# A transformer layer on eight cores: Wo and FFN in 128x32 column tiles beside attention, with row transposes by DMA

**Profile.** How to read it: one execution, slowest core, us unless ns; L and a number is a source line. 1 busy time by engine, 2 the same in 40 slices (tenths; PEclk the granted TensorE clock), 3 DMA queues, 4 the chain that set the end, 5 groups by cost and what they waited for, 6 DMA issues and landing times.

```text
span 1937.7 us, 35119 instructions; the slowest of 8 cores (1910.5 to 1937.7 us)
## 1 busy us (share of the span) xinstructions
PE 1603.8 (83%) x12306; PEld 598.9 (31%) x12346; DVE 1028.6 (53%) x1429; ACT 1352.3 (70%) x1452; POOL 222.5 (11%) x189
## 2 busy tenths in 40 slices
PE   4878797878747888898989798998997998976886
PEld 2434342222212223333323232332332333323443
DVE  4446443589688644545545635536636445456442
ACT  2445464999949788787888877878887787743332
POOL 2333451111111000000000000000000000001000
PEclk9889898999979999999999999999998999988888
DMA  9867757997968211111232101124111111030000
GB/s 204 240 205 223 214 156 234 278 286 229 220 203 255 98 47 47 58 47 58 71 121 78 73 22 61 41 86 141 53 47 58 47 58 58 1 98 12 12 12 22
DMA packets 73734, 216.86 MB, mean 112 GB/s; under 512 B 6784, under 2 KB 35584, under 8 KB 65056
## 3 DMA queue, kind: packets, MB, share of 16 engines
q1 hardware_dynamic: 42032, 109.65, 17.4%
q0 software_dynamic: 23472, 75.60, 14.1%
q10 hardware_dynamic: 8064, 29.36, 5.1%
HBM read 191.63 MB, written 31.46 MB: 115 GB/s over the span
## 4 chain that ended last, share of the span: by engine, by line
PE 51%; DVE 13%; ACT 9%; DMA 6%; issue 6%; DVEq 6%; SPq 6%; POOL 1%; ACTq 1%; another core or an unknown queue 0%; POOLq 0%
PE PS L939 12%; PE PS L973 9%; PE PS L876 9%; PE PS L854 8%; ACT Et L1064 8%; SPq L271 5%; PE PS L886 3%; DVEq L1128 3%; DMA h<-w2T 2%; PE PS L910 2%; PE PS L624 2%; DVE wgt L1129 2%; PE PS L609 2%; DMA vscr<-vst 2%; DVE hm L1198 2%
## 5 line engine op out<-in xcount | busy, mean ns | idle before, releaser
L1064 ACT ACTIVATE Et<-PS,negG 128x1024 bf16<-128x1024 f32 x1024 | 1065.1, 1135 | 237.8 <-PE PS L857 201.2
L854 PE MATMUL PS<-Qp,Kp 64*128 64x512 bf16 x1024 | 364.5, 387 | 133.2 <-ACT Et L1064 116.3
L857 PE MATMUL PS<-Qp,Kp 64*128 64x512 bf16 x1024 | 371.9, 394 | 0.0
L876 PE MATMUL PS<-Et,Vp 128*32 128x512 bf16 x4096 | 322.9, 399 | 38.0 <-DVEq L1092 35.3
L939 PE MATMUL PS<-w1q,q1f 128*128 128x512 fp8e4 x1024 | 257.3, 390 | 28.3 <-DVE q1f L1244 28.3
L1250 DVE SCALAR_TENSOR_TENSOR h<-PS,c1o,b1b 128x512 f32<-128x512 f32 x128 | 95.7, 748 | 293.4 <-PE PS L939 292.5
L973 PE MATMUL PS<-w2q,q2f 128*128 128x512 fp8e4 x1024 | 240.4, 384 | 1.9 <-ACT q2f L1079 1.6
L854 PEld LDWEIGHTS PS<-Qp,Kp 64*128 64x128 bf16 x1024 | 90.7, 93 | 443.1 <-issue 432.3
L886 PE MATMUL PS<-Et,ones_b 128*32 128x512 bf16 x2048 | 201.5, 394 | 0.0
L624 PE MATMUL PS<-wv_b,zT 128*128 128x512 bf16 x499 | 127.6, 400 | 28.0 <-ACT vst L498 22.8
L939 PEld LDWEIGHTS PS<-w1q,q1f 128*128 128x128 bf16 x1024 | 89.1, 99 | 180.7 <-issue 101.5
(11 more groups left out here) (129 smaller groups left out, 1556.7 us busy)
## 6 DMA issues: line engine op xcount, KB each, us to landing
h<-w2T POOLq DMA_DIRECT2D x64, 512.0 KB, 5.7
Kp<-kscr SPq DMA_DIRECT2D x31, 1024.0 KB, 5.2
Vp<-vscr SPq DMA_DIRECT2D x31, 1024.0 KB, 6.3
w1a<-w1T ACTq DMA_DIRECT2D x32, 512.0 KB, 6.5
h<-w1T POOLq DMA_DIRECT2D x32, 512.0 KB, 5.4
xs<-x_tm ACTq DMA_DIRECT2D x24, 512.0 KB, 6.2
kscr<-kcs SPq DMA_DIRECT2D x64, 128.0 KB
vscr<-vst SPq DMA_DIRECT2D x64, 128.0 KB, 5.5
```

The costliest lines, as they stand in the source:

```text
L854: e.matmul(Sp[it % 2][:, 0:512], K[0:64, j * 128:(j + 1) * 128], Q[0:64, :], start=True, stop=True, tile_position=(0, 0), skip_group_check ...
L857: e.matmul(Sp[it % 2][:, 512:1024], K[64:128, j * 128:(j + 1) * 128], Q[64:128, :], start=True, stop=True, tile_position=(64, 0), skip_gro ...
L876: e.matmul(cV[32 * r:32 * r + 32, :], Vp[b % 2][:, j, 32 * r:32 * r + 32], E[:, 512 * (r // 2):512 * (r // 2) + 512], start=(j == 0), stop ...
L1064: e.activation(Et[it % NE][:], Sp[it % 2], AF.Exp, bias=negG[:, m:m + 1], scale=SCALE).then_inc(SM["aEX"], 1)
```

**Starting point.**

| | before |
|---|---|
| median of 3 runs | 1931.25 us (1930.99 to 1937.96) |
| profiled execution, its own time | 1939.82 us |
| its span on the slowest core (core 6) | 1937.7 us |
| spans of the eight cores | 1910.5 to 1937.7 us |
| TensorE busy | 1603.8 us (83%) |
| ScalarE busy | 1352.3 us (70%) |
| VectorE busy | 1028.6 us (53%) |
| GpSimd busy | 222.5 us (11%) |

**Computes.**

```python
def bitlinear(x, w, b):
    xq = act_quant(rmsnorm(x))       # per row: round(x * 127 / max|x|), scaled back
    wq = weight_quant(w)             # round(w / mean|w|) in -1, 0, 1, scaled back
    return jnp.einsum('bsd,fd->bsf', xq, wq) + b

def attn(x):
    q, k, v = heads(x @ Wq.T), heads(x @ Wk.T), heads(x @ Wv.T)
    q = q * cos - jnp.roll(q, 1, axis=-1) * sin
    k = k * cos - jnp.roll(k, 1, axis=-1) * sin
    a = softmax(einsum('bhqd,bhkd->bhqk', q, k) / 8)
    return einsum('bhqk,bhkd->bhqd', a, v).merge_heads() @ Wo.T

x = x + attn(layernorm(x))
x = x + bitlinear(gelu(bitlinear(layernorm(x), w1, b1)), w2, b2)
```

**Modification.** In the three attention blocks with side work, every Wo and FFN product of 128 rows becomes four products of 32 columns each of the array (`product`); from row tile 12 (`LATE`) on, it stays one of 128. In these blocks the rows are quantised into bf16 and transposed by DMA from SBUF to SBUF (`flip1`, `flip2`), not by TensorE. A new plan (`Plan`) places the products: 5.0 a step, with 3.6 moved from the third step of a head pair to the second. The first row tile of a block is normalised ahead of the other three. In the last stage `h`, `q2s` and `q2f` have a second set, in memory that attention has left, and the order there interleaves neighbouring row tiles. In the first attention block, values and sums alternate between banks 4, 5 and 6, 7, and a step's products stand in another order. In the first stage the store buffers go from 6 to 9 (keys, queries) and from 2 to 3 (values).

```diff
+NKC = 9
+NVS = 3
...
-RATE = 5.2
-TR_COST = 0.6
+RATE = 5.0
+SHIFT = 3.6
+TR_COST = 0.4
...
+    def share(self, step):
+
+        return RATE + {1: SHIFT, 2: -SHIFT}.get(step % (NKT // 2), 0.0)
...
+        for t in range(t0 + 1, t0 + 4):
+            self.wo(t)
+        self.ln[(fb, 1)] = self.step + 1
         for t in range(t0, t0 + 4):
...
+            self.rows_in(t, 0, 8)
             g = self.step + 1
             self.gelu[t], self.rms[t] = g, g + 6
             self.not_before(g)
             if t:
                 self.free = BURST
...
+                self.rows_out(t - 1)
+            self.not_before(g + 10)
...
+    def last_block(self):
...
+        for t in range(t0, NTT):
+            self.rows_in(t, 0, 4)
+            if t > t0:
+                self.turn(t - 1)
+            self.rows_in(t, 4, 8)
+            if t + 1 < NTT:
+                self.new_slot("t1", t + 1, 0, 8, TR_COST)
+            self.rows_out(t - 1)
+        self.turn(NTT - 1)
...
-        cV = bank(4)
-        cD = bank(5)
+
+        def cV(b):
+            return bank(6 if b < NP and b % 2 else 4)
+
+        def cD(b):
+            return bank(7 if b < NP and b % 2 else 5)
...
+        hk = [Kp[i].ap().bitcast(F32) for i in range(2)]
+        qe = [Et[i].ap().bitcast(F16) for i in (4, 5)]
...
+        def q2t(t):
+            return Vp[0] if spare(t) else q2f
...
+            def flip1(t):
+                e.wait_ge(SM["vQ1"], t + 1)
+                if t:
+                    e.wait_ge(SM["pX"], SLOT[("f1", t - 1, 7)] + 1)
+                e.dma_start_transpose(q1f[:], q1b).then_inc(SM["dT1"], 16)
+
+            def flip2(t, q):
+                e.wait_ge(SM["vQ2"], 4 * t + q + 1)
+                if t and q == 0:
+                    e.wait_ge(SM["pX"], SLOT[("f2", t - 1, 1)] + 1)
+                e.dma_start_transpose(q2f[:, 8 * q:8 * q + 8, :], q2b[q % 2]
+                                      ).then_inc(DT2[q % 2], 16)
...
+                for t in range(LATE):
+                    if p == PLAN.gelu[t] and t % 4 < 3:
+                        flip1(t + 1)
+                    if p == PLAN.rms[t]:
+                        flip2(t, 0)
+                        flip2(t, 1)
+                    if p == PLAN.rms[t] + 2:
+                        flip2(t, 2)
+                        flip2(t, 3)
...
+            def product(t, out, rows, w, start, stop):
+
+                if t >= LATE:
+                    return e.matmul(out, rows, w, start=start, stop=stop,
+                                    skip_group_check=True)
+                for r in range(4):
+                    mm = e.matmul(out[32 * r:32 * r + 32, :],
+                                  rows[:, 32 * r:32 * r + 32], w,
+                                  start=start, stop=stop,
+                                  tile_position=(0, 32 * r),
+                                  skip_group_check=True)
+                return mm
...
             def ffn2(t, hf):
                 if hf == 0:
-                    e.wait_ge(*DONE[SLOT[("t2", t, 3)]])
+                    if t >= LATE:
+                        e.wait_ge(*DONE[SLOT[("t2", t, 3)]])
+                    else:
+                        e.wait_ge(DT2[0], 32 * (t + 1))
+                        e.wait_ge(DT2[1], 32 * (t + 1))
...
             def quant2(t, q):
                 e.drain()
...
+                r = e.tensor_scalar(q2row(t, q), hs(t, q * 1024, 1024),
+                                    s2c[:, 0:1], RND, ALU.mult, ALU.add)
+                if t < LATE:
+                    e.drain()
+                    r = e.tensor_scalar(q2b[q % 2], q2row(t, q), RND, None,
+                                        ALU.subtract)
+                r.then_inc(SM["vQ2"], 1)
```

More of the change, by code:

```diff
@@ L46, in __init__ @@
         self.slot_step = {}
[L47 to L48 removed]
+        self.ops = [0] * NSTEP
+        self.burst = [0] * NSTEP
         self.ln, self.gelu, self.rms = {}, {}, {}
+        self.step, self.credit, self.free = STEPS, 0.0, 0
         for fb in range(NQB):
             self.one_block(fb)
[L52 to L53 removed]
+        self.rows_out(NTT - 1)
+    def share(self, step):
+        return RATE + {1: SHIFT, 2: -SHIFT}.get(step % (NKT // 2), 0.0)
     def new_slot(self, kind, t, i, n, cost):
         self.slot[(kind, t, i)] = len(self.slot)
[L57 removed]
+        if self.step < NSTEP:
             for _ in range(n):
@@ L92, in one_block @@
                 self.free = BURST
[L93 to L98, removed]
+                self.rows_out(t - 1)
+            self.not_before(g + 10)
+        assert self.rms[t0 + 3] + 3 < (fb + 2) * STEPS, self.rms
+    def last_block(self):
+        t0 = NTT - 4
+        self.new_slot("t1", t0, 0, 8, TR_COST)
+        for t in range(t0 + 1, NTT):
+            self.wo(t)
+        for t in range(t0, NTT):
[7 more added lines that the diff above has]
+        self.turn(NTT - 1)
 PLAN = Plan()
@@ L224, in build_nc @@
         XSEM = [SM[f"dXa{i}"] for i in range(8)]
-        KSEM = [SM[f"dKS{i}"] for i in range(6)]
+        KSEM = [SM[f"dKS{i}"] for i in range(NKC)]
         ASEM = [SM[f"dA{i}"] for i in range(4)]
-        VSEM = [SM["dVS0"], SM["dVS1"]]
+        VSEM = [SM[f"dVS{i}"] for i in range(NVS)]
         KQ = []
@@ L758, in build_nc, with spare, hs, q2row @@
                 DONE[k] = (SM["vX"], k + 1 - n_act)
+        hk = [Kp[i].ap().bitcast(F32) for i in range(2)]
+        qe = [Et[i].ap().bitcast(F16) for i in (4, 5)]
+        def spare(t):
+            return t in TAIL and t % 2 == 1
+        def hs(t, lo, n):
+            if spare(t):
+                return hk[lo // 2048][:, lo % 2048:lo % 2048 + n]
+            return h[:, lo:lo + n]
+        def q2row(t, q):
+            if t in TAIL and q >= 2:
+                return qe[q - 2]
+            return q2s[q % 2][:]
+        def q2t(t):
+            return Vp[0] if spare(t) else q2f
+        q1b = q1s.ap().bitcast(BF16)
+        q2b = [x.ap().bitcast(BF16) for x in q2s]
+        DT2 = [SM["dT2a"], SM["dT2b"]]
+        LATE = TAIL[0]
         def xbank(k):
@@ L783, in load_wo @@
                             ).then_inc(SM["dWO"], 16)
-            load_kvq(1)
[L786 to L795, removed]
+            def flip1(t):
[9 more added lines that the diff above has]
+                                      ).then_inc(DT2[q % 2], 16)
+            load_kvq(1)
+            for p in range(NSTEP):
+                b, s = divmod(p, NKT // 2)
+                if s == 0 and 1 <= b < NBLK - 1:
+                    load_kvq(b + 1)
+                    if b == 1:
+                        e.dma_start(out=b1b[:], in_=b1r.partition_broadcast(128)
+                                    ).then_inc(SM["dB"], 16)
+                        e.dma_start(out=b2b[:], in_=b2r.partition_broadcast(128)
+                                    ).then_inc(SM["dB"], 16)
+                if p == STEPS - 1:
+                    load_wo(0)
+                if p == PLAN.ln[(p // STEPS - 1, 0)] if p >= STEPS else False:
+                    flip1(4 * (p // STEPS - 1))
+                for t in range(LATE):
[7 more added lines that the diff above has]
+                        flip2(t, 3)
+                    if p == PLAN.rms[t] + 3 and t % 4 == 3:
+                        load_wo(t // 4 + 1)
         @block.gpsimd
@@ L905, in side @@
                         t = 4 * fb + w
[L906 to L948, removed]
-                        if t:
[L950 to L958, removed]
-                                    q2s[q % 2][:, c * 128:(c + 1) * 128],
-                                    eye_h[:])
-                                if c == 7:
-                                    mm.then_inc(SM["pX"], 1)
-                                yield
@@ new lines, in side @@
+                        yield from heads(t)
+                        if t == LATE:
+                            yield from turn1(t)
+                    if fb == NQB - 1:
+                        break
+                    for t in range(4 * fb, 4 * fb + 4):
+                        yield from ffn1(t, 0, 8)
+                        if t:
+                            for hf in range(2):
+                                yield from ffn2(t - 1, hf)
+                for t in TAIL:
+                    yield from ffn1(t, 0, 4)
+                    if t > LATE:
+                        yield from turn2(t - 1)
+                    yield from ffn1(t, 4, 8)
+                    if t + 1 < NTT:
+                        yield from turn1(t + 1)
+                    for hf in range(2):
+                        yield from ffn2(t - 1, hf)
@@ new lines, in heads @@
+            def heads(t):
+                w = t % 4
+                for hf in range(2):
+                    k = SLOT[("wo", t, hf)]
+                    wait_slot(k)
+                    for m in range(NP):
+                        mm = product(
+                            t, xbank(k), ctx[:, m, w * 128:(w + 1) * 128],
+                            wo_v[:, m * 1024 + hf * 512:
```

(109 more changed lines are left out.)

252 lines of the change are left out of this document (125 added, 127 removed), and 4 rows, old and new, of the table SEMS.

**Predicted.** TensorE was taken to bound the three attention blocks with side work, 57% of the span. Gains of 99 us there, 25 in the last stage and 8 for banks and buffers make 132; less 13 for ScalarE gives 1812 us, range 1765 to 1880.

**Effect.** Faster: a run takes 4.8% less time than it did.

The kernel after takes 1845.32 us (median of 4 runs) against 1934.61 us before, measured beside it: a ratio of 0.9515, 95% interval 0.947 to 0.9561. Ratios and intervals here leave out runs in which one die ran at a lower granted clock; the profiled execution after took 1841.89 us.

What follows compares the result with a forecast made beforehand.

Steps and rivals of the forecast that it cites:

- 99: Three attention blocks with side work: 33 us less a block from array shape, transposes and hand-offs, 99 us in three.
- less 13: Given back from the summed gains for ScalarE, which then leaves little slack: 13 us.
- The switch of array shape: Attention blocks with side work: column-tiled side products save one switch per step, 128 x 0.11 = 14 us a block.
- The transposes: Attention blocks with side work: 160 transposes leave TensorE, at 10.6 us for 128, saving 13 us a block.
- The hand-offs around them: Attention blocks with side work: of 38 us TensorE idle, 6 us counted for hand-offs around the transposes.
- The alternating banks and deeper buffers: Alternating banks in the first block and deeper buffers of the projection: 8 us allowed together.
- The last stage: Second set of tiles lets next row tile's work cover GELU, scales and transposes: 46 us idle shrinks by 25 us.
- The way to the other side: Column-tiled side product costs 0.31 us, not 0.24: 21 us slower a block, kernel 1961 us; chance of slower 0.09.

**Why the direction was right and the reasons only in part.**

The kernel takes 1845.3 us against 1934.6 us, ratio 0.9515 (0.947 to 0.9561). The forecast was 1812 us, 1765 to 1880: about 120 us less, of which some 89 came. The main cause of the outcome is not one thing. The last stage gives 34 us (217.6 to 183.6 us): its four hand-offs, from the products of one row tile to those of the next, took 43.8 us in sum and take 10.6 us now (core 2). Two runs on the kernel before show 15 us of the 34, by VectorE's order and GpSimd's addition; the rest is read from the traces. The third and fourth attention block give 20 us each, and the first two together 18 us. There TensorE got rid of row transposes, of the waits around them and of a switch of array shape; single runs show the first and the last to count, while the new plan of the products has no run of its own.

That the total fell into the range is in part luck: all stages but the last gave 61 us where 94 were forecast (99, the 8 for banks and buffers, less 13), the last stage 34 where 25 were.

- *The switch of array shape, read as 0.11 us a step and 14 us a block.* The price was right, the sum was not. With every product beside attention put back to one of 128 columns, the sums again held TensorE 0.32 us and not 0.21 us, and the shorter of two lengths of a step went from 2.38 to 2.48 us; but the block grew by 5 us. The step that failed is the multiplication by 128: 31 of 128 steps have no side work and go at the exponentials' pace (2.0 us a step), and two in five or more of those with five side products take 2.60 us in all three kernels. In these the second of the step's two scores begins 0.14 us after an exponential ends, 0.33 us behind the first with whole products and 0.43 us with column tiles (medians, core 2). In both kinds of step, time saved on TensorE becomes waiting: TensorE's wait for the exponentials grew from 43 to 59 us over the third and fourth block. The Trainium skill, page "TensorEngine Tiling (Array Packing)", section "Key Properties", says that changing the tiling mode drains the engine; this trace agrees that a change costs time, and puts 0.11 us on it.
- *The transposes, 13 us a block by their busy time.* The same failure: giving TensorE 160 idle transposes a block back cost 4.5 us in the second block and 6 to 7 us in the third and fourth.
- *The hand-offs around them, 6 us.* Under-sized: before, the first FFN product of a row tile waited 17.7 us in two blocks for VectorE's copy of the transposed rows, 8.8 us a block; after, not at all. That is read from the traces; no run took this wait alone away. The three, 5, 6 and 9 us, come near the 20 us a block where 33 were forecast. That they simply add up is not shown: TensorE's idle time in the third block is 38 us before and after, so what this wait gave back the exponentials took. Nor is the new plan told apart from them.
- *The alternating banks and deeper buffers, 8 us.* The banks won 35 us in the first block, and nearly all of it was lost again: attention ended that block at 577 us, but VectorE was at the FFN weights until 611 us, and the first Wo product needs the memory they pass through; TensorE waited 32.9 us (all on core 5; 31.4 us is the median of the cores). With one pair of banks put back, the first block took 296 us and not 259, the second 347 and not 379, and the kernel 1842 us: no difference. Leaving out one of VectorE's two passes a weight cut the wait to a median of 12.4 us and the kernel to 1821.6 us; cutting the first pass over them, which takes a mean, to a quarter of the columns left the second block at 377.5 us. So VectorE's time at turning the weights, not that pass, makes most of it; the load of Wo itself takes another 10 us. I had not followed the weights' preparation to its end.
- *The last stage, 25 us of idle time by a second set of tiles.* The stage won more, 34 us, and not by the sets of h and transposed rows: with one set of these it took 183.5 us, the same. With the transposes put back behind the second product it took 187.2 us. In the kernel before, quantising ahead of the copy of the last product won 3.2 us, and leaving out GpSimd's late addition as well 20 us in all. Of these, 5.1 us are GpSimd's closing drain (0.20 us in that run, 5.28 us before and after), which the new kernel does not save, so 15 of the 34 us are covered. The hand-offs show the whole: on core 2 they took 43.8 us before, 35.3 us with the quantisation ahead, 27.1 us without the addition and 10.6 us in the new kernel. It has four row buffers, so that all four quarters are quantised before VectorE copies that product out, and that copy is what lets GpSimd start: the addition still holds up a quantisation (2.38 us once, and not 0.81), but none that TensorE waits for. The 32 transposes of a row tile then stand without a wait, 1.8 us and not the 3.7 us that they took without the addition, and the eight ahead of a first product come before a second product, so that their copy is ready in time. These two have no run of their own; the extra row buffers belong to the predicted second set, so that part of the forecast is neither shown nor refuted. TensorE's clock gained with it: it was at 1.2 GHz for 56 us of the stage before and for 26 us after (core 2), and the stretches that went began in the waits of 3 to 7 us ahead of the transposes.
- *The way to the other side, a column-tiled product at 0.31 us and not 0.24.* It did not come: five took 1.19 us after, 1.18 before. The 0.31 us was the busy time of a short burst with its run-out, which the next products overlap: the two value sets are busy for 0.61 us, and the sums start 0.44 us after them.

**What to carry to other kernels.**

Read the price of a part from start to start, as here, but multiply it only by the steps in which that engine is the one the others wait for; two engines at 331 and 296 of 369 us share the path. When a stage is made faster, look for what must be ready at its end: here VectorE's weights ended at nearly the same time (605 us before, 599 us after, medians of the cores), and 35 us won became a wait of 31. In a chain of small instructions between two products, look for one that takes far longer than its size, and for what another engine did in just that time. When a run leaves work out, look also at the end of the program for what else went with it.

**What the runs showed of the hardware.**

GpSimd's addition of two SBUF tiles (2.36 us) held up some VectorE instructions until it was over. A product of two single columns took 2.69 us and not 0.16, and ended with the addition; a quantisation of a quarter row, one SBUF tile by scalars, took 3.04 us and not 0.75, and ended 0.6 us after it. Without the addition both took their short time. A VectorE instruction with one input in PSUM and one in SBUF took its usual 0.75 us in the middle of such an addition in the kernel after. The Trainium skill, page "SBUF — State Buffer", section "Who interferes with whom", says that the two engines share a pair of SBUF ports, that a VectorE instruction with two SBUF inputs needs it against a GpSimd instruction that reads SBUF, that one in a two-port mode, which `tensor_scalar` can enter, contends with GpSimd too, and that whoever comes second blocks fully. The measured times agree with the block; which came first they do not show (VectorE's instructions are recorded 0.31 and 0.12 us ahead of the addition), nor in which mode the quantisation ran.

GpSimd's closing drain took 5.28 us on all eight cores of both kernels, and 0.20 us in the run whose last stage had no addition on GpSimd; why is open.

A DMA transpose of 128x1024 bf16 from SBUF to SBUF landed 3.3 us after its issue (3.1 to 11.7 us), and held the issuing queue 1.22 us, beside the loads of keys and values. Four 32-column products side by side took as long as one of 128 columns: 131.0 us for 2048 against 130.7 us for 512.
